# A graph layer's edge weights finished ahead of the mixer loop, and denominators summed in one product

### What is the reference?

```python
xn = _layernorm(x, axis=-1)
# graph attention: 4 heads, self loops added to src and dst
h = (xn @ W).reshape(N, HEADS, HEAD_DIM)
e = leaky_relu(a_src[src] + a_dst[dst], 0.2)
m = segment_max(e, dst)
e = exp(e - m[dst])
out = segment_sum(e / segment_sum(e, dst)[dst] * h[src], dst) + bias
# mixer: 8 heads of 32 columns, qn and kn normalized
y = 0.5 * einsum(qn, qn, kv_mod) + scale**2 * einsum(qn, kv) + scale**4 * vsum
y_norm, y = y[..., :1], y[..., 1:]
x = x + gnn + (y / y_norm) @ Wproj.T + bproj
x = x + ffn(_layernorm(x, axis=-1))        # top 2 of 8 experts
```

### What was edited?

The preparation of edge weights moves ahead of mixer step 0, and edge batches start with step 0 (`S_EDGE = 0`). The coefficient steps are then reached with 66 batches done instead of 50, and the last loop takes 44, eleven for every 14 steps. Forward and backward scans are done once over a table row, and one exchange carries both directions across rows instead of two; equality masks for it are made during the score stage. Scores are loaded back in quarters, their slot gathers no longer wait for the maxima, and log weights and exponentials are in two halves. In the last loop one 512-wide product with a block matrix leaves each head's denominator in all its lanes; ACT adds the node count while copying it, and DVE takes the reciprocal of the full 512 columns. Before, the sums were 16 columns, inverted, widened and transposed back.

```diff
-EN, ED = 17, 16
+EN, ED = 11, 14
...
-        S_BULK = 7
-        S_EDGE = S_BULK + 1
+        S_EDGE = 0
...
+            pool.wait_ge(s_mxd, 16)
+            for u in range(2):
+                idx = bass.IndirectOffsetOnAxis(gs_i[:, u:u + 1], 0)
+                pool.indirect_dma_start(sl_sco[:, u]..., None, scr_d, idx).then_inc(s_slg, 16)
             pool.wait_ge(s_mxd, 32)
             for u in range(2):
                 pool.indirect_dma_start(sl_max[:, u]..., None, max_d, idx).then_inc(s_slg, 16)
-                pool.indirect_dma_start(sl_sco[:, u]..., None, scr_d, idx).then_inc(s_slg, 16)
             pool.wait_ge(s_dpu, NL)
             for b in range(NBT):
                 gather(b)
...
+            def edge_maxima():
+                for h in range(GH):
+                    ins = V.tensor_tensor_scan(fwd[:, :, h], fadd, sco[:, h, :], -BIG, ALU.add, ALU.max)
+                st(ins)
+                for h in range(GH):
+                    ins = V.tensor_tensor_scan(back(mx5[:, :, h]), back(badd), back(fwd[:, :, h]), -BIG, ALU.add, ALU.max)
...
+            def carried_maxima():
...
+                for q in range(2):
+                    for h in range(GH):
+                        ins = V.scalar_tensor_tensor(mx5[:, :, h], ends[q], cin[:, q, h:h + 1], mx5[:, :, h], ALU.add, ALU.max)
...
+            for m in range(2 * LOC_A):
+                local_onehots(m)
+            edge_maxima()
+            for m in range(2 * LOC_A, 2 * LOC_B):
+                local_onehots(m)
+            for i in range(LOC_A):
+                local_values(i)
+            row_maxima()
+            for m in range(2 * LOC_B, 2 * LOC_C):
+                local_onehots(m)
+            carried_maxima()
...
+            for i in range(LOC_C, NL // 2):
+                local_onehots(2 * i)
+                local_onehots(2 * i + 1)
+                if i > LOC_C:
+                    local_values(i - 1)
+            local_values(NL // 2 - 1)
+            for q in halves:
+                ins = score_logits(q)
+            dve.wait_ge(s_slw, 10)
+            for q in halves:
+                log_weights(q)
...
             for step in range(S_T):
                 t = step
-                if step:
-                    locals_of(step)
...
-                if 0 <= step - S_SCAN < 5:
-                    scan(step - S_SCAN)
-                if step == S_BULK:
-                    bulk_weights()
                 edge_batches(edges(step)[1:])
...
             def denominators(r):
                 w = width(r // KD)
                 pe.wait_ge(s_z16s, r + 1)
-                for j in range(w // P):
-                    last = MM(ps[:, 5, j * QC:(j + 1) * QC], tq[r % 2][:, j * P:(j + 1) * P], blocks[:, 0:P:MD], ...)
-                last.then_inc(s_dn, 1)
-            def spread(r):
-                for j in range(w // P):
-                    last = TR(ps[:, 5, j * P:(j + 1) * P], tq[r % 2][:, j * P:(j + 1) * P], identf[:, :])
+                MM(ps[:, 5, 0:w], blocks[:, :], tq[r % 2][:, 0:w], start=True, stop=True).then_inc(s_dn, 1)
...
             def inverses(r):
-                n = width(r // KD) // P * QC
-                dve.wait_ge(s_dn, r + 1)
-                st(V.tensor_scalar(rt[:, 0:n], ps[:, 5, 0:n], float(N), None, ALU.add))
-                st(V.reciprocal(rt[:, 0:n], rt[:, 0:n]))
-                V.tensor_copy(tq[r % 2][:, 0:n * MD]..., over(rt[:, 0:n], MD)).then_inc(s_den, 1)
+                w = width(r // KD)
+                dve.wait_ge(s_rbc, r + 1)
+                st(V.reciprocal(rbc[r % 2][:, 0:w], rbc[r % 2][:, 0:w]))
```

More of the change, by code:

```diff
@@ L349, in gps_layer @@
         badd = view(C, 2352, EP)
+        ends = [view(A, AP0 + 7872 + u * EP, EP) for u in range(2)]
+        links = view(A, OH0 + 908, 4 * P, "p (q n) -> p q n", n=P)
+        heads_of = view(A, AP0 + 8656, 3 * P, "p (q n) -> p q n", n=P)
         fwd = view(C, 2744, EP * GH, "p (e h) -> p e h", h=GH)
-        rowv = view(C, 4312, 8 * P, "p (q n) -> p q n", n=P)
         sl_src = view(C, 5336, 2 * GE, "p (u w) -> p u w", u=2).bitcast(I32)
@@ L393, in gps_layer @@
         early = ER * (S_A - S_EDGE)
-        T_KP = 5
         KW = MD + SQ
         kwin = ps[:, 5, 0:MH * KW].rearrange("p (h c) -> p h c", c=KW)
[L398 to L404, removed]
+        LOC_A, LOC_B, LOC_C = 2, 3, 4
+        HALF = NL // 2 * LS * TE
+        SCO_WORDS = ((0, 2), (0, 3), (1, 2), (1, 3))
+        MAX_WORDS = ((0, 0), (0, 1), (0, 4), (1, 0), (1, 1), (1, 4))
         def edges(step):
@@ L702, in _, with store_scores, load_scores @@
             load_edges(dst, dsc_i, s_edst_l)
-            def store_scores(q):
+            def store_scores(q, chunks=range(JB)):
                 sp.wait_ge(s_fe, q + 1)
-                for c in range(JB):
+                for c in chunks:
                     sp.dma_start(ap(sc_d, (c * NQ + q * FP) * GH * EF, [[EF, NQ], [1, EF]]),
                                  fst[q % 2][c * NQ:(c + 1) * NQ, :]).then_inc(s_scd, 16)
+            def load_scores(q, chunks=range(JB)):
+                sp.wait_ge(s_scd, 16 * JB * (q + 1))
+                for c in chunks:
+                    a = c * NQ + q * FP
+                    sp.dma_start(sco[a:a + FP, :, 0:EF], sc_d[a:a + FP]).then_inc(s_scl, 16)
             sp.wait_ge(s_prep, 1)
@@ L744, in _ @@
                     store_scores(m // 4 - 1)
+                if m == 7:
+                    sp.wait_ge(s_hst, 16 * NT)
+                if m % 4 == 3 and m > 3:
+                    load_scores(m // 4 - 1)
             def load_locals(m):
@@ L988, in _ @@
                 act.copy(fst[q % 2], ps[:, 6 + q % 2, 0:EF]).then_inc(s_fe, 1)
+            act.wait_ge(s_fe, 4)
+            for c in range(JB // 2, JB):
+                act.dma_start(ap(sc_d, (c * NQ + 3 * FP) * GH * EF, [[EF, NQ], [1, EF]]),
+                              fst[1][c * NQ:(c + 1) * NQ, :]).then_inc(s_scd, 16)
             act.wait_ge(s_ga, 16 * EI)
@@ L993, in _ @@
             A_.copy(sco[:, :, EF:EP], gat.rearrange("p g h -> p h g")).then_inc(s_scl, 1)
+            act.wait_ge(s_scd, 16 * JB * 4)
+            for c in range(JB // 2, JB):
+                a = c * NQ + 3 * FP
+                act.dma_start(sco[a:a + FP, :, 0:EF], sc_d[a:a + FP]).then_inc(s_scl, 16)
             def weight_columns(b):
@@ L1072, in slot_words @@
                     A_.copy(f, v[:, 0:TE, :]).then_inc(s_slw, 1)
+            act.wait_ge(s_scl, 16 * 4 * JB + 1)
+            A_.copy(scot, sco.rearrange("p h e -> p e h")).then_inc(s_sct, 1)
+            act.wait_ge(s_sct, 1)
+            act.dma_start(scr_d.rearrange("g w -> (g w)").rearrange("(p e) -> p e", p=P),
+                          scot.rearrange("p e h -> p (e h)")).then_inc(s_mxd, 16)
+            act.wait_ge(s_b7, 1)
+            act.wait_ge(s_mxd, 16)
+            for p, (u, k) in enumerate(SCO_WORDS):
+                slot_words(p, u, k)
+            act.wait_ge(s_shr, 1)
+            act.dma_start(max_d.rearrange("g w -> (g w)").rearrange("(p e) -> p e", p=P),
+                          mx5.rearrange("p e h -> p (e h)")).then_inc(s_mxd, 16)
+            for p, (u, k) in enumerate(MAX_WORDS):
+                slot_words(len(SCO_WORDS) + p, u, k)
+            act.wait_ge(s_zrow, 1)
+            act.wait_ge(s_slg, 16 * 8)
+            A_.copy(C[:, 0:FL].rearrange("p (n c) -> p n c", n=20), under(zrow[:, 0:FL // 20], 20)).then_inc(s_accz, 1)
+            q = (NT * ACOL - FL - NS * TE) // 8
+            A_.copy(C[:, FL + NS * TE:].rearrange("p (n c) -> p n c", n=8), under(zrow[:, 0:q], 8)).then_inc(s_accz, 1)
+            for i, q in enumerate((slice(0, HALF), slice(HALF, NS * TE))):
+                act.wait_ge(s_wl, i + 1)
+                A_.activation(wm[:, q, 0:GH], wm[:, q, 0:GH], ACT.Exp).then_inc(s_we, 1)
+            act.wait_ge(s_we, 2)
             for step in range(S_T):
@@ L1089, in _ @@
                     q_out(t - 2)
[L1090 to L1107, removed]
-                if step == S_BULK:
-                    act.wait_ge(s_wl, 1)
-                    A_.activation(wm[:, :, 0:GH], wm[:, :, 0:GH], ACT.Exp).then_inc(s_we, 1)
-                    act.wait_ge(s_we, 1)
             for step in range(S_T, S_A):
@@ L1130, in squares_of_sums @@
                     A_.activation(z16[:, 0:w], ps[:, 5, 0:w], ACT.Square).then_inc(s_z16s, 1)
-                if c == 3:
-                    act.wait_ge(s_rb, r + 1)
+                if c == 2:
+                    act.wait_ge(s_dn, r + 1)
                     if r >= 2:
                         act.wait_ge(s_yT, r - 1)
-                    A_.copy(rbc[r % 2][:, 0:w], ps[:, 5, 0:w]).then_inc(s_rbc, 1)
+                    A_.activation(rbc[r % 2][:, 0:w], ps[:, 5, 0:w], ACT.Identity, bias=nodes[:, 0:1]).then_inc(s_rbc, 1)
             for n in range(ZR + 1):
@@ L1271, in side @@
                     for u in range(2):
-                        last = TR(ps[0:NT, 5, u * P:(u + 1) * P], tsel[:, u, :], identf[:, :])
```

(122 more changed lines are left out.)

166 lines of the change are left out of this document (49 added, 117 removed).

### What does the profiler show before the change?

How to read it: one execution, slowest core, us unless ns; L and a number is a source line. 1 busy time by engine, 2 the same in 40 slices (tenths; PEclk the granted TensorE clock), 3 DMA queues, 4 the chain that set the end, 5 groups by cost and what they waited for, 6 DMA issues and landing times.

```text
span 1354.7 us, 25698 instructions
## 1 busy us (share of the span) xinstructions
PE 1169.9 (86%) x7992; PEld 851.8 (63%) x7993; DVE 797.6 (59%) x1680; ACT 713.7 (53%) x2419; POOL 741.8 (55%) x690
## 2 busy tenths in 40 slices
PE   5989756778888879999999995557999999999996
PEld 4655433345555555555545564457999999999995
DVE  7789779789999855445454457975323322322321
ACT  2700011599999999777777774331333333333331
POOL 5577302877777777777777775702333333333322
PEclk9989867989999879999999998558999999999998
DMA  6654664333333333333333335951212112212211
GB/s 206 224 163 151 215 217 157 92 107 102 103 103 100 99 101 101 117 102 117 115 116 101 114 113 181 388 201 32 35 35 40 31 34 37 33 33 35 34 22 13
DMA packets 69857, 146.34 MB, mean 108 GB/s; under 512 B 16040, under 2 KB 44028, under 8 KB 68604
## 3 DMA queue, kind: packets, MB, share of 16 engines
q0 software_dynamic: 34688, 74.47, 21.5%
q1 hardware_dynamic: 33292, 67.96, 14.3%
q10 hardware_dynamic: 1776, 2.65, 0.6%
HBM read 125.55 MB, written 20.41 MB: 108 GB/s over the span
## 4 chain that ended last, share of the span: by engine, by line
PE 56%; DVE 22%; ACT 6%; issue 6%; POOL 5%; DMA 2%; DVEq 2%; SPq 1%; POOLq 0%; ACTq 0%
PE ps L1608 15%; PE ps L1618 14%; PE ps L1308 6%; POOL arena L874 5%; ACT arena L1010 5%; DVE arena L1891 4%; PE ps L1246 4%; PE ps L1511 3%; PE ps L1523 3%; PE ps L1215 2%; DVE acc L1900 1%; DVEq L1895 1%; PE ps L1255 1%; DVE arena L1848 1%; PE ps L1469 1%
## 5 line engine op out<-in xcount | busy, mean ns | idle before, releaser
L874 POOL DMA_INDIRECT arena<-h_d,tables x440 | 455.0, 1034 | 135.2 <-issue 129.8
L1010 ACT ACTIVATE arena<-arena 128x64 f32<-128x64 f32 x1280 | 317.5, 337 | 3.2 <-DMA arena<-h_d,tables 3.2
L1308 PE MATMUL ps<-arena 128*128 128x264 f32 x880 | 226.1, 402 | 20.8 <-DVE acc L1900 11.3
L916 POOL DMA_INDIRECT out<-acc,tables x56 | 89.0, 1589 | 254.9 <-DVE acc L2283 241.3
L1608 PE MATMUL ps<-acc 128*128 128x128 f32 x1792 | 211.2, 277 | 0.0
L1608 PEld LDWEIGHTS ps<-acc 128*128 128x128 f32 x1792 | 206.7, 194 | 0.1
L1308 PEld LDWEIGHTS ps<-arena 128*128 128x128 f32 x880 | 163.5, 196 | 64.9 <-issue 33.5
L1618 PE MATMUL ps<-arena,acc 128*128 x896 | 202.5, 379 | 0.0
L1177 ACT ACTIVATE acc<-ps,b_s 128x128 f32<-128x128 f32 x448 | 128.2, 369 | 120.1 <-PE ps L1608 120.0
L1618 PEld LDWEIGHTS ps<-arena,acc 128*128 128x128 f32 x896 | 166.0, 190 | 20.3
L2271 DVE COPY acc<-arena 128x1024 f32 x112 | 80.4, 718 | 121.9 <-PE ps L1608 121.4
(11 more groups left out here) (379 smaller groups left out, 1545.0 us busy)
## 6 DMA issues: line engine op xcount, KB each, us to landing
arena<-dl_d SPq DMA_DIRECT2D x22, 640.0 KB, 7.0
arena<-lo_d SPq DMA_DIRECT2D x16, 656.0 KB, 4.2
arena<-h_d,tables POOLq DMA_INDIRECT x440, 2.8
arena<-in_w SPq DMA_DIRECT2D x4, 1664.0 KB, 11.7
arena<-in_w SPq DMA_DIRECT2D x4, 1632.0 KB, 25.9
arena<-hi_d SPq DMA_DIRECT2D x16, 287.0 KB, 4.8
h_d<-arena SPq DMA_DIRECT2D x25, 128.0 KB, 4.4
xn_d<-acc SPq DMA_DIRECT2D x5, 640.0 KB, 4.4
```

Of the source, the lines that this page charges most:

```text
L874: pool.indirect_dma_start(gb[u][:, k, 0:D], None, h_d, bass.IndirectOffsetOnAxis(tsrc[:, j:j + 1], 0)).then_inc(s_gg[u], 16)
L916: pool.indirect_dma_start(out, bass.IndirectOffsetOnAxis(pidx[:, j:j + 1], 0), ys[j % 2], None, bounds_check=N - 1, oob_is_err=False, comp ...
L1010: ins = A_.activation(v, v, ACT.Copy, scale=wm[:, m + k, h:h + 1])
L1308: last = MM(ps[:, 6 + s, 0:ACOL], oh[b % OB][:, m, :], gb[u][:, m, :], start=(k == 0), stop=(k == TE - 1))
```

### What were the times without the change?

| what | us |
|---|---|
| median time of three runs | 1358.76 |
| the profiled execution, its own time | 1356.39 |
| its span in the trace | 1354.7 |
| busy PE / DVE / ACT / POOL | 1169.9 / 797.6 / 713.7 / 741.8 |
| last source-score selection ends, mixer tile 0 begins | 151.3 |
| last loop: first edge product in the chain after the coefficient steps | 519.0 |
| last gather has landed | 829.5 |
| reciprocal on DVE, 16 and 100 elements a row | 0.24, 0.78 |
| a round's denominators on PE: eight small products, four transposes | 1.05, 0.66 |

### What happened to the run time?

The kernel now needs 1.1% more time.

The changed kernel takes 1372.78 us (median of four runs, 1371.69 to 1376.34) where the kernel before takes 1358.61 us beside it: the ratio is 1.0111, with a 95% interval of 1.0093 to 1.0129. It is slower by 14 us, where 13 us less was forecast. The profiled execution took 1372.8 us, its span is 1371.1 us.

The account below looks back on a forecast made before the run. Gathers were taken to bound the coefficients' readiness (35 us lost) and PE's products mainly the last loop (28 + 12 + 8, some 48 us won); about 13 us won in sum gave 1345 us, range 1322 to 1364 us.

Parts of the forecast that it names:

- 13 us less was forecast: Whole kernel: 48 us won in the last loop less 35 us lost before the coefficients, about 13 us won.
- 48 us won in the last loop: Last loop: shrinks by some 48 us, from fewer batches (28), wide denominators (12) and no gather wait at its end (8).
- 35 us lost ahead of it: Ahead of the last loop: gathers for 66 batches make coefficients ready near 550 us, not 515, 35 us lost.
- The preparation was estimated at 65 us: Edge-weight preparation without the mixer: lasts about 65 us, to 215 us, which saves 57 us.
- gathers start near 201 us: Preparation: node-row gathers were to start near 201 us; before the change they started at 237 us.
- 5.2 us a batch: GpSimd's gathers: pace of 5.2 us a batch, so 66 batches last until 544 us.
- the coefficients ready near 550 us: Coefficient steps: gathers of 66 batches make the coefficients ready near 550 us, not at 515.
- DVE's own work in the preparation: Preparation: DVE's one-hots, scans and logits take some 45 us; the rest is waiting for tables and the maxima.
- the wide denominators (12 us): Last loop: one product replacing eight products and four transposes saves about 1 us a round, 12 us.
- 28 us for sixteen batches fewer: Last loop: 16 batches fewer at 1.78 us of products each save 28 us.
- 8 us for gathers that no longer hold the end: End of the last loop: gathers no longer hold it up, which saves some 8 us.
- the rival: Last loop: reciprocal and ACT's squares keep rounds at 22.6 us, time 1379 us; chance of slower 0.16.

### Why was the prediction wrong?

**The main cause.** The changed kernel asks for 66 batches ahead of the last loop, and its gathers can't have them there in time. The last loop begins at 569.0 us, 48.1 us later than before, and is only 30.8 us shorter; the difference of 17.3 us is the slowdown (14 us over the runs). With only two of a batch's four rows gathered from the ninth batch on, the last loop begins 12.9 us earlier, its length unchanged, and the kernel takes 1360.09 us, a ratio of 1.0027 (1.0017 to 1.0038) to the kernel before, where the change as made has 1.0111 (1.0093 to 1.0129): waiting for gathers is most of the slowdown. With the eight batches of the coefficient steps left to the last loop, and nothing else changed, the kernel takes 1349.07 us, a ratio of 0.9946 (0.9928 to 0.9964).

**The steps that failed.** The prediction set 48 us won in the last loop against 35 us lost ahead of it. The profiled executions show 30.8 us against 48.1. So 13 us of the miss lie ahead of the last loop, in the length of the preparation, which sets when gathers start. The other 17 us lie in the last loop, 16 of them in the price of the batches that it no longer has and of its wait for gathers at the end.

**The preparation was estimated at 65 us and takes 78.** The prediction had gathers start near 201 us, 5.2 us a batch, and the coefficients ready near 550 us. The form was right, and the pace nearly: from the first gather at 216.45 us to the end of the 264th at 564.07 us they take 1.32 us each, 5.27 a batch. The start was wrong by 15 us. DVE's own work in the preparation is some 54 us in place of 45; it waits another 22 us for local tables. Each table is 640 KB, and DMA moves 313 GB/s from 180 to 216 us. With the second half of all tables behind the sixth left out, the gathers start at 208.7 us, 7.7 us earlier, and the kernel takes 1367.02 us (ratio 1.0057). Before the change the same loads were spread over eight mixer steps, where DVE waited 0.2 us for them. A further part is the order on PE, which waits 5.4 us for gathered score rows with local scores behind them. Moving that order alone gave no gain, since it held back the maxima; with this mended, gathers start some 5 us earlier, but the time (1370.59 us) was not told apart from the change's, so what this part is worth in time stays open.

The work ahead of the coefficients came late as well: the coefficient steps begin at 522.4 us in place of 487.7, whether the gathers are halved or not (522.9). With half of the rows the last loop begins at 556.1 us, 35.2 us later than before. That is the predicted 35 us, but by luck: they were to come from the gathers, and there they come from the work ahead, with ACT's scaling of the rows as the bound of the coefficient steps.

**The last loop: the shrinking was over-sized, 48 us against 30.8.** Of its three terms, the wide denominators (12 us) were about right: with the old ones put back the loop is 10.7 us longer and the kernel takes 1386.35 us. The size is in part luck: the forecast was 1 us in each round, and most rounds differ by 0.4 to 0.6 us and three by 1.6 to 2.2 us, two of them at a granted clock of 0.93. The other two terms, 28 us for sixteen batches fewer and 8 us for gathers that no longer hold the end, were to give 36 us together. With the old denominators kept, the loop went from 318.8 us with 60 batches to 298.7 us with 44: 20.1 us. The batches were priced at the 1.78 us of their products. With the wide denominators eight batches more lengthen the loop by 12.0 us, 1.5 us each, and a round with three batches takes 0.74 us less than one with four where its third step is the empty one. PE then waits 0.78 us for ACT's copy of the denominators, a wait that the batch's products had covered. The end did wait for gathers before the change, and PE waited 4.3 us there and elsewhere in the loop for ACT to scale rows; how the 20.1 us split between the batches and the end is not shown.

**Why the denominators win here and not before.** In the kernel before, the wide denominators alone gave 1357.75 us, a ratio of 1.0003: its rounds got 0.45 us shorter and its end waited for gathers. In the changed kernel POOL starts its last gather at 820.7 us, 36 us before the loop ends, and waits 34.6 us for buffers during the last loop, so PE's time counts. The change moved the wait for gathers from the end of the last loop to the steps before its start.

**What of the rival.** The prediction's way to a slower kernel was that rounds keep their 22.6 us because the reciprocal of 512 columns, and squares on ACT, bound them; it gave 1379 us. It has the right sign of the time by the wrong cause: the reciprocal takes 3.35 us (estimated 3), but only one sum on DVE waited for it, 0.9 us, PE waited 0.4 us for the squares in the last loop, and a round with three batches takes at most 21.46 us. The chances leaned on a difference of 13 us between two large terms, 48 and 35 us; a miss of 13 us in one was enough to bring it to nothing, and the miss of 17 us in the other made the kernel slower. The range of 1322 to 1364 us had no room for both.

**A version that beats the kernel before.** The change without batches in the coefficient steps took 1349.07 us and, measured again, 1352.04 us (ratio 0.9959, 0.9943 to 0.9975). There the coefficient steps last 14.6 us in place of 46.6, for 12.0 us more in the last loop. The kernel before with the same two edits (wide denominators, no batches in the coefficient steps) and its old preparation took 1354.9 us (ratio 0.9972, 0.9949 to 0.9994): its gathers start 20 us later and end the loop. These intervals overlap, so it is not shown that the new preparation gains anything on top.

### What carries over to other kernels?

When work is pulled ahead of a barrier, ask for each thing it needs when its last piece can be there: a stream that starts at S and gives one piece in p us has the nth piece at S + n p, whatever time the engines have. Price the same batch in every place it can stand; here each of eight batches cost 4.1 us in the coefficient steps (the last loop began at 569.0 us with them and at 536.2 without) and 1.5 us in the last loop, and moving them was worth more than the whole change lost. Price it by what waits once it is gone, not by the length of its products. Work that was hidden under other steps brings its loads out into the open when it is put in one place: here DVE's wait for tables grew from 0.2 to 22 us.

### What did the runs show of the hardware?

The gathers slow down beside certain work of DVE. The first ones of the changed kernel, timeline of POOL:

```profile
217.71 0.97 POOL L878 DMA_INDIRECT arena<-h_d,tables  x1 [0.30 <-issue]
218.99 1.78 POOL L878 DMA_INDIRECT arena<-h_d,tables  x1 [0.30 <-issue]
221.07 0.96 POOL L878 DMA_INDIRECT arena<-h_d,tables  x1 [0.31 <-issue]
222.34 1.80 POOL L878 DMA_INDIRECT arena<-h_d,tables  x1 [0.30 <-issue]
...
231.99 0.96 POOL L878 DMA_INDIRECT arena<-h_d,tables  x1 [0.30 <-issue]
```

From 219 to 230 us, while DVE works on logits of 880 elements with two inputs from SBUF, five of six gathers take 1.8 us to issue in place of 0.96; behind that they are back at 0.96. The sixth, at 221.07 us, starts just as DVE stops for 1.2 us:

```profile
222.24 1.07 DVE L2002 TENSOR_TENSOR arena<-arena 128x880 f32<-128x880 f32 x1 [1.18 <-ACT acc L1088]
```

The gather at 217.71 us took 0.97 us although this work had begun at 216.79 us. The Trainium skill, GPSIMD Engine Reference, section Specifications, says that GpSimd shares its SBUF interfaces with VectorE, with contention for DVE instructions of two SBUF inputs. The rows agree with it, but for the one at 217.71 us; no run here took this work away to show it. The five cost the gathers some 4 us (five times 0.83).

PE at the lower of its two clock levels (1.2 GHz, granted 0.50) was seen where it had to wait: from 180 to 216 us it was busy 15 of 36 us. In the coefficient steps of the changed kernel, from 522 to 569 us, the granted clock was 0.86 in the mean, and the products of a batch, 1.78 us in the last loop at a granted clock of 1.00, took 3.70 us at 535.57 us.
